# Slot 0's first X from ScalarE's DMA queue, keys' and queries' weights in two transfers, context scaled ahead of X, one unread product at the keys

### What is the reference?

```python
x = L0(x, ctx)            # cross-attention, 16 heads: rmsnorm(x), rmsnorm(ctx); softmax; rmsnorm(x + out)
x = L1(x, ctx, index)     # each token looks at up to three neighbouring context rows
x = L2(ctx, x)            # causal self-attention, cross-attention, feed-forward, three layer norms
x = L3(x, ctx, ctx)       # cross-attention, 16 heads of 64, layer norm

# L0, where the change acts; query is x (16, 256, 256), context is (16, 120, 256)
q_norm = query * rsqrt(mean(query**2) + EPS) * g_q
c_norm = context * rsqrt(mean(context**2) + EPS) * g_c
Q, K, V = q_norm @ Wq, c_norm @ Wk, c_norm @ Wv
out = softmax(Q K^T * scale + mask) V @ Wo
return rmsnorm(query + out, g_out)
```

### Which lines change?

Slot 0's X is issued first in ScalarE's program instead of by SyncE behind the context, and the columns of gains (`COLS`) are issued right after it, ahead of the first activation. The keys' and the queries' weights of L0 come in a transfer each, with a semaphore each. In slot 0's order the context's scaling comes before X's squares, and the context's transposition and copies before X's scaling. Before the keys there is one unread product instead of four.

```diff
-WEIGHTS_OF = {"k": "kq0", "q": "kq0", "v": "v0", ...
+WEIGHTS_OF = {"k": "k0", "q": "q0", "v": "v0", ...
...
 ORDER = [
-    "cnorm.0.0 xnorm.0.0 cscale.0.0 xscale.0.0 cT.0.0@0 xT.0.0@2 k.0.0@1 masks.0.0 km.0.0 marksT.0.0@4 q.0.0@6 "
+    "cnorm.0.0 cscale.0.0 xnorm.0.0 cT.0.0@0 xscale.0.0 xT.0.0@2 k.0.0@1 masks.0.0 km.0.0 marksT.0.0@4 q.0.0@6 "
...
         @block.sync
...
-            load_slot(0)
-            at = offsets["k0"][0]
-            sp.dma_start(W[:, at:at + 6 * D].rearrange("p (j n) -> p j n", j=3)[:, 0:3:2, :],
-                         wall[:, at:at + 6 * D].rearrange("p (j n) -> p j n", j=3)[:, 0:3:2, :]).then_inc(weights_in["kq0"], 16)
+            sp.dma_start(CX[0][:, :], ctx[0]).then_inc(ctx_loaded[0], 16)
+            load("k0", "k0")
+            load("q0", "q0")
...
         @block.scalar
         def _(act):
+            act.dma_start(X[0][:, :, :], FIRST_X).then_inc(x_loaded[0], 16)
+            act.dma_start(COLS[:, :], cols).then_inc(cols_in, 16)
             act.wait_ge(ones_ready, 1)
             act.activation(WARM[:, :], ONEF[:, :], ACT.Exp)
-            act.dma_start(COLS[:, :], cols).then_inc(cols_in, 16)
...
                 if st.name == "k" and s == 0:
-                    unread(bank(st)[:, 0:P], 4)
+                    unread(bank(st)[:, 0:P], 1)
```

More of the change, by code:

```diff
@@ L58 @@
 READERS = {"0": [("OUT", "0", 0)], "1": [("OUT", "1", 0)], "S": [("OUT", "S", 0)], "V3": [("v3", "3", 0), ("v3", "3", 1)]}
-WEIGHTS_OF = {"k": "kq0", "q": "kq0", "v": "v0", "v3": "V3", "k3": "K3", "q3": "Q3", "OUT3": "O3", "f1": "F1", "f2": "F2"}
+WEIGHTS_OF = {"k": "k0", "q": "q0", "v": "v0", "v3": "V3", "k3": "K3", "q3": "Q3", "OUT3": "O3", "f1": "F1", "f2": "F2"}
 ROWS = ["g_out", "g1", "b1", "g2", "b2", "b_ff2", "g3", "b3"]
@@ L335, in build @@
         PS = stack.enter_context(nc.psum_tensor("PS", [P, BANKS, 512], F32))
-        weights_in = {n: sem(f"weights_in_{n}") for n in [blk for blk, _ in BLOCK_WIDTHS] + ["kq0", "v0", *FOLLOWS]}
+        weights_in = {n: sem(f"weights_in_{n}") for n in [blk for blk, _ in BLOCK_WIDTHS] + ["k0", "q0", "v0", *FOLLOWS]}
         cols_in, rows_in, rows8_in = sem("cols_in"), sem("rows_in"), sem("rows8_in")
@@ L416, in build @@
         TABLE = [ROWS_OF_BOTH[r * 6 * D:(r + NROWS) * 6 * D] for r in FIRST_ROW]
+        FIRST_X = x[0].rearrange("(t p) c -> p t c", p=P)
         block = stack.enter_context(nc.Block())
```

### What does the profiler show before the change?

How to read it: one execution, slowest core, us unless ns; L and a number is a source line. 1 busy time by engine, 2 the same in 40 slices (tenths; PEclk the granted TensorE clock), 3 DMA queues, 4 the chain that set the end, 5 groups by cost and what they waited for, 6 DMA issues and landing times.

```text
span 225.7 us, 5002 instructions; the slowest of 8 cores (221.7 to 225.7 us)
## 1 busy us (share of the span) xinstructions
PE 209.4 (93%) x1983; PEld 161.7 (72%) x1983; DVE 140.4 (62%) x287; ACT 113.1 (50%) x323; POOL 58.2 (26%) x128
## 2 busy tenths in 40 slices
PE   5899999999998898979889999999999999999991
PEld 5788557687745467757665778867888888788780
DVE  5328464979999898485887873147247533567133
ACT  3756556663331114638327033432459578998700
POOL 3122730642000113536721113623500050000020
PEclk9999999999999999999999999999999999999999
DMA  5999926674308724757005000000000000000002
GB/s 99 286 282 336 349 109 201 206 277 142 87 0 213 131 99 75 106 55 210 3 1 189 0 3 0 3 0 0 4 0 0 0 3 0 0 4 0 3 2 91
DMA packets 26176, 20.13 MB, mean 89 GB/s; under 512 B 20718, under 2 KB 23130, under 8 KB 24874
## 3 DMA queue, kind: packets, MB, share of 16 engines
q1 hardware_dynamic: 25434, 16.67, 27.3%
q0 software_dynamic: 576, 3.15, 4.2%
q10 hardware_dynamic: 144, 0.01, 0.0%
HBM read 16.73 MB, written 3.09 MB: 88 GB/s over the span
## 4 chain that ended last, share of the span: by engine, by line
PE 60%; DVE 22%; DMA 7%; issue 4%; ACT 3%; POOL 2%; SPq 1%; POOLq 0%; DVEq 0%
PE PS L1061 17%; PE PS L1376 11%; DVE MX L910 5%; PE PS L1286 4%; DMA US<-scratch,ROW 4%; PE PS L1041 4%; PE PS L1257 4%; PE PS L1310 3%; PE PS L1301 3%; DVE US L886 3%; PE PS L1356 2%; PE PS L1119 2%; DMA X<-x 2%; DVE W1S L925 2%; DVE PT L923 2%
## 5 line engine op out<-in xcount | busy, mean ns | idle before, releaser
L910 DVE TENSOR_REDUCE MX<-PS 128x8 f32<-128x960 f32 (+2 forms) x32 | 32.1, 1047 | 12.8 <-PE PS L1200 6.6
L1061 PE MATMUL PS<-XT,W 128*128 128x256 f32 x144 | 33.3, 383 | 0.0
L1061 PEld LDWEIGHTS PS<-XT,W 128*128 128x128 f32 x144 | 26.6, 190 | 4.4 <-issue 0.6
L1376 PE MATMUL PS<-W,WIDE 128*128 128x256 f32 x128 | 28.7, 381 | 0.0
L1376 PEld LDWEIGHTS PS<-W,WIDE 128*128 128x128 f32 x128 | 24.0, 190 | 3.6 <-ACT WIDE L752 0.4
L596 POOL TENSOR_TENSOR RSTD<-VAR,NHALF 128x2 f32<-128x2 f32 (+1 forms) x10 | 6.5, 657 | 73.3 <-DVE VAR L1018 73.3
L785 ACT ACTIVATE US<-PS,NM 128x120 f32<-128x120 f32 x64 | 22.5, 425 | 3.6 <-DVE NM L917 3.6
L1061 PE MATMUL PS<-W,XT 128*128 128x256 f32 (+1 forms) x64 | 19.4, 441 | 0.5 <-ACT XT L696 0.5
L917 DVE TENSOR_REDUCE NM<-PS 128x4 f32<-128x480 f32 x16 | 9.6, 650 | 14.5 <-PE PS L1257 14.5
L1286 PE MATMUL PS<-US 32*120 32x256 f32 (+2 forms) x256 | 16.3, 368 | 1.5 <-ACT MXT L756 0.6
L1041 PE MATMUL PS<-W,CTS 128*120 128x256 f32 (+1 forms) x48 | 17.3, 489 | 0.0
(11 more groups left out here) (165 smaller groups left out, 382.2 us busy)
## 6 DMA issues: line engine op xcount, KB each, us to landing
W<-wall SPq DMA_DIRECT2D x9, 1024.0 KB, 10.0
scratch<-WIDE SPq DMA_DIRECT2D x6, 240.0 KB, 3.4
ROW<-rows SPq DMA_DIRECT2D x1, 1024.0 KB, 13.4
X<-x SPq DMA_DIRECT2D x2, 256.0 KB, 6.1
W<-wall SPq DMA_DIRECT2D x1, 512.0 KB, 7.2
W<-wall SPq DMA_DIRECT2D x2, 256.0 KB, 8.8
scratch<-WIDE SPq DMA_DIRECT2D x2, 256.0 KB, 2.7
VS<-scratch SPq DMA_DIRECT2D x4, 128.0 KB, 4.8
```

The costliest lines, as they stand in the source:

```text
L910: dve.tensor_reduce(dst, src, AX.X, ALU.max, negate=True).then_inc(d_empty[s], 1)
L1061: ins = pe.matmul(out, lhs[k], rhs[k], start=(k == 0), stop=(k == 1))
L1376: ins = pe.matmul(b[:, 0:D], WIDE[s][:, k * T + i * P:k * T + (i + 1) * P], w[:, k, :], start=(k == 0), stop=(k == 7))
```

### How fast was the old version?

| | |
|---|---|
| time, median of 3 runs | 226.8 us (226.26 to 227.04) |
| profiled execution, its own time | 227.71 us |
| its span on the slowest core, core 0 | 225.7 us |
| spans of cores 1 to 7 | 224.4, 221.9, 222.8, 221.7, 223.2, 224.5, 223.7 us |
| mean granted TensorE clock, cores 0 to 7 | 0.998, 0.989, 0.998, 1.000, 0.999, 0.997, 0.989, 0.996 |
| busy on core 0: TensorE, VectorE, ScalarE, GpSimd | 93%, 62%, 50%, 26% |
| chain that ended last | PE 60%, DVE 22%, DMA 7%, issue 4%, ACT 3%, POOL 2% |

### Faster or slower?

About level: a run takes 0.44% more time than it did.

The changed kernel takes 227.61 us against 226.82 us before (medians of 21 runs each); the ratio of the times is 1.0044, 95% interval 1.0029 to 1.0058. It is slower, by 0.8 us by the medians and 1.0 us by the ratio, where 0.8 us less was forecast. The ratios leave aside the few executions in which a die ran disturbed; the medians hold them, which moves none by more than 0.12 us.

What follows compares the result with a forecast made beforehand. The prediction took the start on core 0, a single line of work, as the bound: 1.3 - 0.4 = 0.9 us off the start, 0.8 at the end, so 226.8 - 0.8 = 226.0 us, 8 times in 10 within 224.6 to 227.5.

Steps and rivals of the forecast that it cites:

- That the start decides the time: Start on core 0, a single line of work: TensorE then has hardly a gap, so the start goes through to the end.
- Three unread products out, 1.3 us off: Before the keys on core 0: removing three of four unread products saves 3/4 of 1.71 = 1.3 us.
- landing before they are wanted: Keys' weights at the start: claimed to land before they are wanted either way; no time counted.
- X lands half a microsecond earlier: Slot 0's input transfer: X no longer queues behind the context's transfer, estimated at half a microsecond earlier.
- core 0's 3.9 us unchanged: Context's time at the start: taken as 3.9 us, with copies then running from 7.4 to 8.65 us.
- 0.4 us given back because the copies stand ahead of X's scaling: ScalarE, slot 0: context copies precede X's scaling, so X is turned at about 9.2 instead of 8.77 us, 0.4 us back.
- The sum, 0.9 us off the start and 0.8 at the end: Whole start: 1.3 - 0.4 = 0.9 us off, of which 0.8 was expected at the end, giving 226.0 us.
- its strongest way to the other side: TensorE's slow clock lasting through queries and scores: about 1.6 us more, 227.6 us; slower by over 0.3% given 0.20.

### Why was the prediction wrong?

**The main cause.** X's transfer beside the context's, together with the context handled ahead of X, leaves TensorE idle twice at the start: up to 1.1 us before the context lands and 1.5 to 1.8 us before X is turned. Four of the eight cores then computed the keys at the clock's low level (1.90 us for eight records that take 1.05 at the high one), and the slowest also most of the queries (3.21 us against 1.99). With three more unread products in the stretch before X is turned, and nothing else, the kernel took 226.07 instead of 227.61 us though X was turned no earlier: that is the clock's share, 1.5 us. In the kernel before, four cores were at the low level at the same point, but what they computed there was the four unread products ahead of the keys (1.73 to 1.92 us for eight records), and their queries all took 1.99 us. Either part undone removes the loss: with X behind the context in SyncE's queue again it took 225.57 us, with the old order 225.25 us, with both undone 225.64 us. So each is about neutral alone, and the pair costs about 2 us. What the clock does not account for goes with X being turned later, which no run isolates. The pair outweighs what the rest of the change gives: without it the kernel is 1.1 us faster than before (ratio 0.9953, 0.9929 to 0.9978).

**That the start decides the time: right.** From slot 0's first scores to the end it is 209.6 to 210.0 us on every core before, and 209.6 to 209.9 us after.

**Three unread products out, 1.3 us off: the size was off.** Up to the keys it came true on core 0: they began 0.75 us earlier with X turned 0.5 us later. But the products' full price at the low clock was taken for time won. Made alone in the kernel before, the edit brought the keys forward by 1.0 us on the mean core and gave 226.45 us, a ratio of 0.9998 (0.9974 to 1.0023). On its slowest core keys took 1.90 and queries 2.80 us: useful work took the place of the products at the low level. Two other cores then had to wait 0.5 and 0.2 us for the keys' weights, which the forecast had landing before they are wanted; in the kernel before, core 5 already waited 0.3 us for them. In the changed kernel, with two transfers, no core did.

**X lands half a microsecond earlier: right with the old order, lost with the new one.** With X's own queue kept and the order put back, X's squares began at 4.65 us on the mean core, against 5.15 before. In the changed kernel ScalarE handled the context first: its scaling waited 1.17 us on core 0 for factors from GpSimd, and X's squares stood behind it, so they began only at 6.07 us on the mean core. And the context itself landed later beside X: it was taken up at 3.98 instead of 3.19 us on the mean core. The forecast used core 0's 3.9 us unchanged; there it became 4.16, but on core 4 it went from 3.06 to 4.33. The Trainium skill, "DMA: Bandwidth & Descriptors", section "Queues, rings and completion order", says that each DMA engine takes turns between the queues that have work; the later landing agrees with it.

**0.4 us given back because the copies stand ahead of X's scaling: right on core 0, too small elsewhere.** Core 0 turned X at 9.29 where 9.2 was forecast; the copies took 1.4 us there, not 1.2. On the mean core it went from 7.71 to 9.05, 1.3 us, and on core 4, the earliest before, from 6.84 to 9.38. The early cores had slack, 4.0 us between the fastest and the slowest span, and used some of it up: the fastest span went from 221.7 to 222.8 us.

**The sum, 0.9 us off the start and 0.8 at the end: the step that failed.** On core 0 the keys did begin 0.75 us earlier. The sum stopped there and charged nothing for the clock behind them: keys and what stands behind them lost 0.2 us, the queries 1.2 us, and the scores began 0.7 us later than before. The forecast named the clock as its strongest way to the other side and put it at 227.6 us, which is what was measured, but gave slower a chance of one in five, and the median lies just outside the range, whose upper end was 227.5. That the figure fits this well is partly luck: it let the low level last through the scores, which ran at the high one (1.09 us, as before), and it did not see that X's own queue was needed for the loss. The idle stretch could be read from the forecast's own times: with the context transposed by about 7.4 us and X turned at 9.2, TensorE has one unread product for 1.8 us.

**What stays open.** The kernel with both undone differs from the kernel before by the two weight transfers, the earlier transfer of the gains and the one product, and is 0.5% faster, while the one product alone gave nothing; which of the others helps, or how much of it is the spread between runs, was not tried. The weights' own transfers are a candidate, as the waits for them are gone. The changed kernel with its four products at the keys put back was not run, so it is not shown that the pair would hurt with them in place. Each kernel was profiled in one execution, and the moment at which the clock rises was read in that one alone. With two more products ahead of the context's landing the kernel took 226.78 us, and why three of its twelve runs still took 227.9 to 228.4 us was not seen.

### What carries over to other kernels?

Where a start runs on unread products, an edit is judged by the idle stretches that it leaves on TensorE as well as by when the next useful product can begin: write down TensorE's idle time between the first product and the first real ones, before and after. Two reorderings that are each harmless can hurt together; undo them one at a time before giving up either. When the slowest of eight cores sets the time, do the sum for an early core too, since a transfer that lands late on all of them takes away slack that the slowest core's rows don't show.

### What did the runs show of the hardware?

In one execution the cores' clocks rise at quite different moments: in that of the changed kernel the keys took 1.90 us on cores 0, 2, 6 and 7 and 1.05 us on the other four, though they begin at 10.13 us on core 3 and at 10.33 on core 6. The Trainium skill, "TensorE: Matmul & The Clock Gate", part 1, says that throttled is the default state and that activity releases it; the runs agree, as three added products ahead of X brought the keys from 1.90 to 1.05 us on core 0.

The clock can also fall again at the start. On core 1 of the kernel before, two records of a transposition took 0.43 us at 7.19 us, after an idle stretch of 1.81 us; after one more of 0.54 us, the four records that turn X took 1.11 us at 8.39, where they take 0.66 at the high level (busy time of the engines in each stretch; the granted clock is the number before the last two):

```profile
6.00:8.00 2.00, 0.66 (x4) 0.47 (x4) 0.17 (x1) 1.31 (x6) 0.90 (x2) 1.00 1.06 227
8.00:10.00 2.00, 1.61 (x8) 1.61 (x9) 1.69 (x6) 2.00 (x8) 0.00 (x0) 0.52 0.97 272
```

0.52 is close to the lower of the two levels, 1.2 of 2.4 GHz, and core 1's eight unread records after 9.29 us took 1.91 us. An idle stretch of about this length need not bring the clock down: with X behind the context in SyncE's queue, core 0 had one of 1.70 us before X was turned and its keys took 1.05 us. And a granted clock of 1.00 at the start does not show the high level: core 0's eight unread records took 1.92 us in the kernel before although its granted clock reads 1.00, so the level has to be read from the durations.

Issuing the 256 KB of X from a second queue did not bring both inputs early: X came 0.5 us earlier on the mean core where ScalarE was free to take it (4.65 instead of 5.15 us), and the context's 120 KB came 0.8 us later (3.98 instead of 3.19).
